# ScalarE writes the causal mask into PSUM ahead of the scores and normalises rows in a 16-head attention

**Profile.** How to read it: one execution, slowest core, us unless ns; L and a number is a source line. 1 busy time by engine, 2 the same in 40 slices (tenths; PEclk the granted TensorE clock), 3 DMA queues, 4 the chain that set the end, 5 groups by cost and what they waited for, 6 DMA issues and landing times.

```text
span 948.3 us, 19788 instructions
## 1 busy us (share of the span) xinstructions
PE 897.8 (95%) x5355; PEld 703.1 (74%) x5355; DVE 780.0 (82%) x1753; ACT 529.7 (56%) x878; POOL 570.2 (60%) x672
## 2 busy tenths in 40 slices
PE   3788799999999999999999999999999999999998
PEld 2566577777776776778878878878878878878886
DVE  5886888888989987898798798798798798798664
ACT  0344356565555657656656656656656656656554
POOL 6122585555555567767667667667667567567665
PEclk9999899999999999999999999999999999999999
DMA  9100233333323333434424434424424434434531
GB/s 352 75 0 1 38 52 49 52 46 51 48 43 49 49 50 70 134 97 139 137 98 140 134 98 140 134 99 140 135 98 140 134 97 140 134 99 139 135 132 56
DMA packets 65592, 93.76 MB, mean 99 GB/s; under 512 B 11088, under 2 KB 30672, under 8 KB 65264
## 3 DMA queue, kind: packets, MB, share of 16 engines
q1 hardware_dynamic: 65432, 92.89, 35.6%
q10 hardware_dynamic: 88, 0.10, 0.0%
HBM read 77.15 MB, written 3.15 MB: 85 GB/s over the span
## 4 chain that ended last, share of the span: by engine, by line
PE 70%; DVE 15%; issue 6%; ACT 4%; POOL 4%; DVEq 1%; DMA 0%; POOLq 0%; ACTq 0%
PE PS L839 5%; PE PS L840 5%; PE PS L841 5%; PE PT L841 5%; PE PT L839 5%; PE PT L840 5%; PE PB L1240 4%; PE PB L1241 4%; PE PB L1243 4%; PE PS L999 4%; DVE BUF L1770 3%; PE PT L1022 3%; PE PB L1037 3%; PE PT L1024 3%; PE PS L1001 2%
## 5 line engine op out<-in xcount | busy, mean ns | idle before, releaser
L1770 DVE TENSOR_TENSOR BUF<-PS,CWB 128x512 f32<-128x512 f32 x256 | 175.3, 685 | 78.4 <-ACT PS L772 69.2
L772 ACT ACTIVATE PS<-PS 128x512 f32<-128x512 f32 x256 | 149.0, 582 | 103.8 <-PE PS L841 102.4
L1778 DVE TENSOR_TENSOR BUF<-BUF,PT 128x512 f32<-128x512 f32 x192 | 132.0, 688 | 9.8
L1446 DVE TENSOR_REDUCE MX<-PS 128x2 f32<-128x512 f32 (+1 forms) x192 | 129.6, 685 | 11.1 <-PE PS L1001 8.1
L556 POOL TENSOR_TENSOR WL<-BUF,WH 128x512 fp32r<-128x512 f32 x64 | 82.9, 1296 | 63.6 <-ACT WH L782 63.3
L839 PE MATMUL PS<-YHI,GUH 128*128 (+1 forms) x264 | 103.9, 394 | 7.0 <-DVE BUF L1778 7.0
L556 POOL TENSOR_TENSOR PRX<-BUF,PRX 128x512 fp32r<-128x512 f32 x64 | 83.0, 1297 | 45.6 <-ACT PRX L782 45.2
L556 POOL TENSOR_TENSOR HID<-VP,HID 128x512 fp32r<-128x512 f32 x64 | 82.8, 1294 | 42.3 <-ACT HID L782 41.4
L675 ACT ACTIVATE BUF<-PT 128x1536 f32<-128x1536 f32 x64 | 92.9, 1451 | 26.3 <-PE PT L1024 25.9
L556 POOL TENSOR_TENSOR PRY<-BUF,PRY 128x512 fp32r<-128x512 f32 x64 | 83.1, 1298 | 40.5 <-ACT PRY L782 40.5
L840 PE MATMUL PS<-YLO,GUH 128*128 (+1 forms) x264 | 103.5, 392 | 0.0
(11 more groups left out here) (371 smaller groups left out, 2273.6 us busy)
## 6 DMA issues: line engine op xcount, KB each, us to landing
CWB<-CWD SPq DMA_DIRECT2D x512, 128.0 KB, 2.8
YLO<-YHI SPq DMA_DIRECT2D x96, 48.0 KB
YLO<-HL SPq DMA_DIRECT2D x94, 48.0 KB
GUW<-gu SPq DMA_DIRECT2D x1, 4224.0 KB, 16.4
WD<-wd SPq DMA_DIRECT2D x1, 2112.0 KB, 21.3
X<-x SPq DMA_DIRECT2D x4, 512.0 KB, 5.7
out<-X SPq DMA_DIRECT2D x8, 256.0 KB, 3.2
YHI<-HL SPq DMA_DIRECT2D x32, 48.0 KB
```

Source lines behind the costliest of these rows:

```text
L772: s.activation(EG[u % 3], EG[u % 3], ACT.Silu).then_inc(e_silu, 1)
L1446: v.tensor_reduce(MX[:, col:col + 512 // k], PS[:, bank * 512:(bank + 1) * 512].rearrange("p (j k) -> p j k", k=k), AX.X, ALU.max).then_in ...
L1770: v.tensor_tensor(SIL[u % 2], EG[u % 3], CW[u % SLOTS], ALU.mult).then_inc(e_act, 1)
L1778: v.tensor_tensor(PRF[u % 4], SIL[u % 2], EU[u % 3], ALU.mult).then_inc(e_prod, 1)
```

**Timings so far.**

| what | us |
|---|---|
| median of 3 runs | 949.52 (949.24 to 949.85) |
| the profiled execution's own time | 949.99 |
| its span in the trace | 948.3 |
| granted TensorE clock, mean over the span | 0.994 |

**Reference program.**

```python
def _layernorm(x, axis=-1, eps=1e-05):
    m = jnp.mean(x, axis=axis, keepdims=True)
    v = jnp.var(x, axis=axis, keepdims=True)
    return (x - m) / jnp.sqrt(v + eps)

# third sublayer, on _layernorm(x)
q = split_heads(x @ Wq) + pos[None, None]
k = split_heads(x @ Wk) + pos[None, None]
v = split_heads(x @ Wv)
scores = jnp.einsum('bhqd,bhkd->bhqk', q, k) * DIM_K ** (-0.5)
scores = jnp.where(causal_mask[None, None], m_inf, scores)
attn = jax.nn.softmax(scores, axis=-1)
out = jnp.einsum('bhqk,bhkd->bhqd', attn, v)
...
return out @ Wo
```

**Modification.** TensorE's mask matmul behind `scores_first` goes in every group but the first. In its place ScalarE writes the mask into the first bank, by a Copy from the bf16 mask to PSUM, and the scores matmul accumulates on it (`start=False`). The write for group n + 3 stands behind the exponential of group n in ScalarE's order and waits for the first maxima of group n + 2. The masks of the second and third bank stay matmuls. From sequence 2 on the rows are normalised by ScalarE (Identity with a scale and a bias) behind that write in the second group, in place of VectorE; the bias, minus mean times reciprocal deviation, is made once by VectorE and GpSimd.

```diff
@@ GpSimd, rstd_tiles
+                if k > 0:
+                    pool.wait_ge(t_neg, 1)
+                    pool.wait_ge(t_rstd, k + 1)
+                    g.tensor_tensor(SHIFT[:, cols], SHIFT[:, cols], RS[:, cols], ALU.mult).then_inc(t_shift, 1)
@@ ScalarE
+            def norm_sequence(b):
+                act.wait_ge(t_tr, b)
+                act.wait_ge(t_shift, 1 if isinstance(b, int) and b < 4 else 4)
+                for t in range(2):
+                    at = 2 * b + t
+                    s.activation(OH2[:, t * 128:(t + 1) * 128], X[:, bass.ds(at * D, D)], ACT.Identity,
+                                 scale=RS[:, bass.ds(at, 1)], bias=SHIFT[:, bass.ds(at, 1)]).then_inc(t_norm, 1)
+
+            def mask_first(n):
+                act.wait_ge(s_max, 3 * n - 2)
+                s.activation(PS[:, 0:512].rearrange("p (j k) -> p j k", k=128),
+                             causal.unsqueeze(1).broadcast_to([P, 4, 128]), ACT.Copy).then_inc(first_mask, 1)
@@ ScalarE, sequence
+                    if begins(b) and gr == 0:
+                        mask_first(2)
                     exps(b, gr)
+                    if not last or gr < 1:
+                        mask_first(b * GROUPS + gr + 3)
+                    if gr == 1 and before(b + 2):
+                        norm_sequence(b + 2)
@@ ScalarE, ahead of the first sequence
+            act.wait_ge(ld_cb, 16)
+            mask_first(1)
             sequence(0, 0, True, False)
@@ TensorE, scores_first
-                if not begins(b) or gr > 0:
-                    pe.wait_ge(s_max, 3 * n - 2)
                 keys = KM[gr].rearrange("p (j k) -> p j k", k=256)
                 dst = PS[:, 0:512].rearrange("p (j k) -> p j k", k=128)
+                if not begins(b) or gr > 0:
+                    pe.wait_ge(first_mask, n)
+                    mm(dst, QS[gr][:, 0:128], keys[:, :, 0:128], start=False, stop=True, skip_group_check=True
+                       ).then_inc(s_mm, 1)
+                    return
                 mm(dst, QS[gr][:, 0:128], keys[:, :, 0:128], start=True, stop=True, skip_group_check=True)
                 mm(dst, ident_bf, causal.unsqueeze(1).broadcast_to([P, 4, 128]), start=False, stop=True,
                    skip_group_check=True).then_inc(s_mm, 1)
@@ VectorE, tile_variance
+                if a > 0:
+                    v.tensor_scalar(SHIFT[:, a:b], MV[:, a:b], -1.0, None, ALU.mult).then_inc(t_neg, 1)
@@ VectorE, norm_sequence
-                if not (isinstance(b, int) and b < 4):
-                    dve.wait_ge(t_rstd, 5)
@@ VectorE, sequence
-                    if gr == 1 and before(b + 2):
-                        norm_sequence(b + 2)
@@ VectorE, ahead of the first sequence
-            dve.wait_ge(t_rstd, 2)
             sequence(0, 0, True, False)
```

More of the change, by code:

```diff
@@ L128, in two_layers @@
         NMR = sb("NMR", [P, TILES])
+        SHIFT = sb("SHIFT", [P, TILES])
         COLS = sb("COLS", [P, 3 * B])
@@ L209, in two_layers @@
             sem(n) for n in ("st_mm", "prob", "masked", "pv_mm", "u_cp", "u_tr", "u_rec", "o_norm"))
+        first_mask, t_neg, t_shift = (sem(n) for n in ("first_mask", "t_neg", "t_shift"))
         o_tr, o_cp, o_mm, x3_done = (sem(n) for n in ("o_tr", "o_cp", "o_mm", "x3_done"))
```

**Forecast.** The prediction took TensorE to set the attention's pace, VectorE close behind; 14.5 us for the mask matmul plus 5 for the normalisation less 6 for waits made 13.5 us off 949.5, so 936 us, range 930 to 943.

**Outcome.** New time over old: 0.9963, so close to no change.

| what | before | after |
|---|---|---|
| median, us | 949.82 (949.24 to 949.86, 5 runs) | 946.17 (945.53 to 946.58, 5 runs) |
| ratio, 95% interval | | 0.9963 (0.995 to 0.9976) |
| profiled execution, own time / span | 949.99 / 948.3 | 945.96 / 944.2 |

A forecast was written before the change was run, and what follows sets the result against it.

The forecast's parts named there:

- The mask matmul at 0.23 us: TensorE's attention stream: removing the mask matmul behind the first scores saves 0.23 us in 63 groups, 14.5 us at most.
- 6 us given back to VectorE's waits: Attention: TensorE's shorter stream meets VectorE's results earlier, so longer waits take back 6 us.
- 5 us for freeing VectorE of the normalisation: Attention, 14 sequences: two 0.62 us normalisations each leave VectorE, 17 us of work, about 5 us of it gained.
- ScalarE's extra work stays off the path: Attention: mask write 0.6 us, normalisations 0.3 us each; the copy is delayed some 0.3 us, its transpose comes over 1 us later.
- the forecast's strongest way to end slower: Attention: ScalarE, held behind the maxima, delays the next scores 0.3 us a group, giving 954 us; slower by over 0.2%: 0.08.

**Why the prediction was wrong.**

The direction was right and the size was not: forecast was a gain of 13.5 us, measured 3.65 us (ratio 0.9963, 0.995 to 0.9976).

**The main cause.** The gain that there is comes from the mask matmul. Its move saves TensorE 0.22 us a group, which shows in full only where TensorE sets the pace. Over the 63 groups that would be some 14 us. Of it 6.6 us reached the span: 3.75 us in sequences 2 to 6, 2.45 us in sequences 7 to 13, and 0.42 us in the last two. The first two sequences gained nothing. Moving the normalisation added nothing anywhere, and 2.5 us were lost in places that the forecast had at nothing.

In sequences 7 to 13, where VectorE also carries the routing of the last layer, half of the groups gained nothing: from the first exponential of a sequence to the third the time is the same within 0.1 us in all seven. One such group was read in both traces, from TensorE's transposes of the previous product to the second scores, which wait for the shifted queries. In the kernel before:

```profile
266.25 0.40 PE L1051 MATMUL PB<-CF,US 128*128 128x128 f32 x2
...
267.40 0.94 DVE L1615 RECIPROCAL CWB<-CWB 128x128 f32<-128x128 f32 x1
...
268.26 0.63 DVE L1446 TENSOR_REDUCE MX<-PS 128x4 f32<-128x512 f32 x1
...
269.27 0.49 PE L999 MATMUL PS<-YHI 128*128 128x512 f32 x1 [0.82 <-DVE YHI L1438]
```

And in the kernel after:

```profile
262.25 0.41 PE L1081 MATMUL PB<-CF,US 128*128 128x128 f32 x2
...
263.41 0.94 DVE L1645 RECIPROCAL CWB<-CWB 128x128 f32<-128x128 f32 x1
...
264.27 0.63 DVE L1476 TENSOR_REDUCE MX<-PS 128x4 f32<-128x512 f32 x1
...
265.28 0.50 PE L1029 MATMUL PS<-YHI 128*128 128x512 f32 x1 [0.82 <-DVE YHI L1468]
```

It is 3.02 us in the first and 3.03 us in the second: the matmul is gone and VectorE's chain is as long as ever. In the six other places of these sequences where the trace of the kernel before shows TensorE idle for the shifted queries, the wait itself has grown by 0.23 to 0.37 us, about the price of the matmul. One of them, before and then after:

```profile
286.58 0.50 PE L999 MATMUL PS<-YHI 128*128 128x512 f32 x1 [0.50 <-DVE YHI L1438]
```

```profile
282.14 0.49 PE L1029 MATMUL PS<-YHI 128*128 128x512 f32 x1 [0.73 <-DVE YHI L1468]
```

With each maximum on VectorE cut from 685 to 417 ns in both kernels of a pair, the mask's move was worth 3.8 us in these sequences and not 2.3, 1.2 us in the last two and not 0.4, and 4.2 us in sequences 2 to 6.

**Where the 9.4 us between forecast and trace lie.** The forecast was the sum of three terms: 14.5 us for the mask matmul, 5 us for the lighter VectorE, less 6 us for longer waits. Against the 4.1 us between the spans:

| what | forecast, us | measured, us |
|---|---|---|
| mask matmul at its price, 63 groups | 14.5 | 13.9 |
| taken back by waits, sequences 2 to 15 | -6 | -5.5 |
| freeing VectorE of the normalisation | 5 | 0 |
| first two sequences, loss against the mask's price | 0 | -2.2 |
| later first exponential | 0 | -0.4 |
| behind the last exponential | 0 | -1.7 |

**The mask matmul at 0.23 us.** Right: 0.22 us measured, read from the ends and not from the row's 0.39 us.

**6 us given back to VectorE's waits.** Right in size: of 0.22 us a group 0.7 us are missing in sequences 2 to 6, 3.7 us in 7 to 13 and 1.1 us in the last two, 5.5 us in all. The forecast had read from a stage average, TensorE busy 49 of 50 us, that TensorE sets the pace, and took the 6 us off as a lump; in which groups they are lost it did not say.

The Trainium skill says in "Perfetto Trace Analysis", Identifying the Most-Contended Engine, that the matmul busy share is no good measure of how near TensorE is to its limit. This trace agrees: TensorE was busy 48.03 of 50 us between 250 and 300 us in the kernel before, and in a group of that stretch it stood 0.82 us waiting for VectorE.

**5 us for freeing VectorE of the normalisation.** This is the step that failed by most: the term was nought. With the normalisation alone moved the kernel took 952.58 us against 949.83, slower by 0.26% (ratio 1.0016 to 1.0037), and sequences 2 to 6 took 80.86 us where they took 80.76. TensorE's waits for the shifted queries stayed at 9.6 us in 200, while VectorE's own waits for TensorE's transposes rose from 5.9 to 11.7 us. The prediction had read waits of TensorE on VectorE as time that any lighter VectorE gives back. But the normalisations stood behind the shifted queries of their group and ahead of a place where VectorE must wait for TensorE's transposes; the freed time was waited out there, 0.72 to 0.89 us in every sequence from 2 to 13, where it had been 0.39 us or less.

**ScalarE's extra work stays off the path.** Right in the attention. The write took 0.60 us as estimated, the normalisations 0.48 us each and not 0.3. With the mask alone moved, sequences 2 to 13 took what they took with both, and the forecast's strongest way to end slower, 0.3 us a group passed on by ScalarE, did not come about.

**What was not in the sum at all.** The second failure: three losses that the sum had at nothing.

- The last layer, whose instructions are the same, ended 1.72 us later behind the last exponential. An edit with no purpose does the same: the kernel before with one 194 ns copy a group added to ScalarE's program kept its attention at 257.3 us, and its last layer took 561.8 us and not 560.0, the whole 951.78 us against 950.15. Every kernel here that was slower there has more ScalarE instructions, and also at least one tile and one semaphore more than the kernel before, so which of them is the cause stays open. The number of ScalarE's instructions does not set the size: from its first gate activation to its last the layer took 561.56 us with the normalisations alone added (28 instructions) and 561.38 us with the whole change (91).
- The first two sequences lost 0.44 us, where the mask should have saved some 1.8 us. In the change GpSimd works there without a gap, powers of 1.67 us, the new bias products, the zeroing of the exponentials and the low parts of the keys in one order; TensorE waits 1.12 us for the zeroing and then 0.99 us for the DMA of the keys, where it had neither wait before. With three of the four products joined in one the second sequence fell from 17.84 to 17.11 us and the first of the two waits to 0.37 us. The wait for the keys stayed at 1.00 us.
- The first exponential started 0.36 us later in the profiled executions. A mask write of 0.58 us now stands ahead of the exponential's table load. This is one execution each, and the start moves by more than that without any such write: the kernel before had it at 115.84 us, and with nothing but its maxima shortened at 116.72.

The whole then adds up: 3.75 + 2.45 + 0.42 - 0.36 - 0.44 - 1.72 = 4.1 us between the spans, 3.65 between the medians. Left open are what slows the last layer, and how much of the remaining loss in sequences 7 to 15 each of VectorE's side tasks carries; neither was tried.

**What to carry to other kernels.**

Price a removed instruction by the ends of its neighbours, but count it only in the groups where its engine does not wait at the next hand-over: look at one period of each kind (with and without side work) before multiplying. To price work taken off a second engine, look where it stands: here it stood ahead of that engine's own wait for the first, and paid nothing. Small preparatory operations are not free on an engine that runs without a gap in that stretch, as GpSimd did in the first two sequences.

**What the runs showed of the hardware.**

- One more small ScalarE copy a group, with the tile and the semaphore that it needs, made a later layer with unchanged instructions 1.8 us slower in 560 (0.3%). The five kernels here with the mask or the normalisation on ScalarE took 1.3 to 2.0 us longer behind the last exponential than the same kernel without. The cause is not known.
- A bf16 mask matmul of 128x512 has a row of 0.39 us and takes 0.22 us of TensorE's stream; ScalarE writes the same 128x512 from bf16 to PSUM in 0.60 us.
- The granted clock fell to 0.50, the 1.2 GHz level, between 105 and 108 us in all these profiled executions. In the kernel before it fell at 108 us, behind 2.71 us in which TensorE had waited for a DMA (until 106.77). It was back at 1.00 by 110 us with the normalisation alone, by 113 to 116 us in most, but only at 125 us with the mask alone. That execution took 948.08 us and the three others of the same kernel 944.38 to 945.71. With the mask alone and halved maxima it fell a second time, from 117 to 123 us; that execution took 941.12 us and the three others 938.71 to 939.03.
